# A patch tower with attention and experts: the normalisation of the 36 patch rows moved from DVE to ACT

### What does this kernel compute?

```python
pe = jax.lax.conv_general_dilated(pixel_values, conv_w, (PS, PS), 'VALID', ...)
red = grid.mean(axis=(3, 5))...          # mean of the 9 patches of a window
q = _ln(red, la_ln_q_g, la_ln_q_b) @ la_wq
kv = _ln(win, la_ln_kv_g, la_ln_kv_b) @ la_wkv      # every patch row, 256 -> 512
attn = jax.nn.softmax(jnp.einsum('bhnd,bhnkd->bhnk', q * scale, k_), axis=-1)
local_out = red + agg @ la_proj_w + la_proj_b
...
def _ln(x, g, b):
    mu = jnp.mean(x, axis=-1, keepdims=True)
    xc = x - mu
    var = jnp.mean(xc * xc, axis=-1, keepdims=True)
    return xc * jax.lax.rsqrt(var + 1e-05) * g + b
```

### What was edited?

The step XH leaves the list of DVE and enters that of ACT, which computes scale times input plus bias in one pass. The scale is the reciprocal root. The bias, minus mean times reciprocal root, is made by one more instruction of one column on Pool at the end of RS. The lists of all four engines are another order of the same steps, up to about the last window; the last lines of each list are the same. The orders below are cut.

```diff
 "act": """
-XE.0 P1.0 XE.1 CE.0 XE.2 CE.1 XE.3 HE.0 CE.2 XE.4 HE.1 KE.0 S1.0 CE.3 XE.5 KE.1 HE.2 CE.4 XE.6 CE.5 XE.7 KE.2 HE.3 CE.6 XE.8 KE.3 HE.4 C1.0 CE.7 XE.9
...
-KE.27 HE.28 CE.30 KE.28 XE.32 CE.31 XE.33 W3.2 CE.32 S7.2 XE.34 HE.29 S8b.2 S8a.2 KE.29 W5a.2 S8c.2 S8d.2 S9a.2 S9b.2 S1.3 HE.30 CE.33 XE.35 HE.31
-E0.0 KE.30 S10.2 CE.34 HE.32 KE.31 HE.33 KE.32 CE.35 W5b.2 S3.3 KE.33 HE.34 W7.2 E1.0 W1.3 KE.34 HE.35 E1.1 W2.3 E1.2 S7.3 KE.35 E1.3 S8a.3 S8b.3 L3.3
...
+XE.0 P1.0 XE.1 CE.0 XE.2 CE.1 XH.0 XE.3 XH.1 HE.0 CE.2 XE.4 KE.0 S1.0 CE.3 XH.2 XE.5 XH.3 HE.1 CE.4 XE.6 KE.1 HE.2 XH.4 CE.5 XE.7 KE.2 HE.3 XH.5 CE.6
...
+KE.29 XH.32 HE.30 XE.33 KE.30 HE.31 XE.34 CE.33 KE.31 HE.32 XH.33 XE.35 CE.34 KE.32 XH.34 W5b.2 CE.35 S3.3 HE.33 XH.35 W7.2 E0.0 S10.2 KE.33 HE.34
+E1.0 W1.3 KE.34 HE.35 E1.1 W2.3 S7.3 E1.2 KE.35 S8a.3 E1.3 S8b.3 L3.3 S8c.3 S8d.3 S9b.3 S9a.3 W3.3 W5a.3 S10.3 W5b.3 S1.4 W7.3 X0.0 X1.0 S1.5 S3.4
...
 "pool": """
...
-CP.10 RS.6 CP.11 RA.7 RS.7 CP.12 RA.8 RM.0 RS.8 W0.0 RA.9 W2.0 RS.9 CP.13 CP.14 RA.10 RS.10 CP.15 S4a.0 S4b.0 RA.11 RS.11 CP.16 S6.0 RA.12 RS.12 RA.13
...
+RS.6 C2.0 RA.7 RS.7 CP.11 RA.8 RM.0 RS.8 W0.0 CP.12 W2.0 CP.13 RA.9 S4a.0 S4b.0 RS.9 RA.10 RS.10 CP.14 S6.0 RA.11 CP.15 CP.16 RS.11 RA.12 RS.12 RA.13
...
 "pe": """
...
-CB.31 XT.33 W3.2 S6.2 CA.32 XT.34 CB.32 S7.2 W4.2 HT.29 S8b.2 S8a.2 KV.29 W5a.2 S8c.2 S8d.2 W6.2 HT.30 CA.33 S1.3 CB.33 XT.35 S2a.3 HT.31 S2b.3 KV.30
-E0.0 CA.34 S10.2 HT.32 CB.34 KV.31 CA.35 S11.2 HT.33 KV.32 CB.35 W5b.2 S3.3 KV.33 S4.3 HT.34 W7.2 E1.0 W1.3 KV.34 S5.3 HT.35 E1.1 S6.3 W2.3 E1.2 S7.3
-KV.35 E1.3 S8a.3 S8b.3 S8c.3 E2.0 S8d.3 E2.1 E2.2 E2.3 W3.3 F.1 W4.3 F.3 W5a.3 F.1 W6.3 F.1 S10.3 W5b.3 S11.3 S1.4 W7.3 S2b.4 S2a.4 F.3 X1.0 F.1 X2.0
...
+S11.1 CA.31 S8a.2 CB.31 S8c.2 W3.2 S8d.2 W4.2 CA.32 W5a.2 CB.32 W6.2 HT.29 S8b.2 S1.3 KV.29 S2a.3 HT.30 S2b.3 XT.33 KV.30 CA.33 HT.31 XT.34 CB.33
+HT.32 KV.31 CA.34 XT.35 CB.34 KV.32 CA.35 W5b.2 CB.35 S3.3 HT.33 W7.2 S4.3 HT.34 E0.0 S10.2 KV.33 S11.2 E1.0 S5.3 W1.3 KV.34 S6.3 HT.35 E1.1 W2.3 S7.3
+E1.2 KV.35 S8a.3 E1.3 S8b.3 S8c.3 S8d.3 E2.0 E2.1 E2.2 E2.3 W3.3 F.1 W4.3 F.3 W5a.3 F.1 W6.3 F.1 S10.3 W5b.3 S11.3 S1.4 W7.3 S2b.4 S2a.4 F.3 X1.0 F.1
...
 "dve": """
-BS.0 XH.0 BS.1 XH.1 Z3.0 S1.0 BS.2 XH.2 BS.3 XH.3 Z5.0 BS.4 XH.4 C1a.0 BS.5 S2a.0 C1b.0 A1.0 BS.6 XH.5 A2.0 BS.7 S2b.0 XH.6 A3.0 XH.7 BS.8 W0.0 GM.0
...
-S2a.3 S2b.3 G2b.2 A1.3 XH.33 A2.3 BS.34 A3.3 XH.34 S11a.2 BS.35 W0.3 S11b.2 XH.35 W1.3 S4a.3 S4b.3 S5.3 S6.3 L0.3 L1.3 L2.3 S8.3 L3.3 G1b.3 G1.3 G3a.3
...
+BS.0 BS.1 Z3.0 S1.0 BS.2 BS.3 BS.4 BS.5 S2b.0 C1a.0 S2a.0 BS.6 C1b.0 A1.0 A2.0 Z4.0 A3.0 BS.7 BS.8 W0.0 W1.0 GM.0 Z5.0 S4a.0 BS.9 S4b.0 S5.0 BS.10
...
+L3.2 L4.2 S11a.1 S8.2 BS.30 W4.2 BS.31 W4b.2 G1b.2 S11b.1 W6.2 G3a.2 S1.3 BS.32 W5.2 G1.2 G3b.2 S2b.3 G2a.2 S2a.3 G2b.2 A1.3 BS.33 A2.3 BS.34 A3.3
+BS.35 W0.3 W1.3 S4a.3 S4b.3 S11a.2 S5.3 S11b.2 S6.3 L0.3 L1.3 L2.3 S8.3 L3.3 G1b.3 G1.3 G3a.3 E2.0 G3b.3 W4.3 G2a.3 W4b.3 G2b.3 W5.3 W6.3 S1.4 S11a.3
...
@@ -532,6 +532,11 @@
                         a.wait_ge(s["set_pe"], READY["vecs_T"])
                     a.wait_ge(s["conv_done"], i + 1)
                     a.copy(pe_sb[:, i % RING, :], pConv[:, 0:C]).then_inc(s["pe_ready"], 1)
+                elif kind == "XH":
+                    b = i % RING
+                    a.wait_ge(s["rstd_done"], i + 1)
+                    a.wait_ge(s["red_added"], i + 1)
+                    a.activation(pe_sb[:, b, :], pe_sb[:, b, :], ACT.Identity, scale=rsp[:, b:b + 1], bias=mvp[:, b, 0:1]).then_inc(s["xhat_done"], 1)
                 elif kind == "HE":
                     if i:
                         a.wait_ge(s["kv_done"], i)
@@ -726,7 +731,9 @@
                     g.wait_ge(s["stats_done"], i + 1)
                     if i >= RING:
                         g.wait_ge(s["xhat_done"], i + 1 - RING)
-                    rstd(rsp[:, i % RING:i % RING + 1], mvp[:, i % RING, 1:2]).then_inc(s["rstd_done"], 1)
+                    r = rsp[:, i % RING:i % RING + 1]
+                    link(rstd(r, mvp[:, i % RING, 1:2]))
+                    g.tensor_scalar(mvp[:, i % RING, 0:1], mvp[:, i % RING, 0:1], r, -1.0, ALU.mult, ALU.mult).then_inc(s["rstd_done"], 1)
                 elif kind == "T1":
                     g.wait_ge(s["tern_in"], 16)
                     link(g.tensor_copy(tw_f, tw_raw.bitcast(I32)))
@@ -1278,11 +1285,6 @@
                     v.wait_ge(s["pe_ready"], i + 1)
                     link(v.bn_stats(bnp[:, i % RING, :], pe_sb[:, i % RING, :]))
                     v.bn_aggr(mvp[:, i % RING, :], bnp[:, i % RING, :]).then_inc(s["stats_done"], 1)
-                elif kind == "XH":
-                    v.wait_ge(s["rstd_done"], i + 1)
-                    v.wait_ge(s["red_added"], i + 1)
-                    v.tensor_scalar(pe_sb[:, i % RING, :], pe_sb[:, i % RING, :], mvp[:, i % RING, 0:1], rsp[:, i % RING:i % RING + 1],
-                                    ALU.subtract, ALU.mult).then_inc(s["xhat_done"], 1)
                 elif kind == "C1a":
                     v.wait_ge(s["bcs_in"], 16 * len(bc_names))
                     v.wait_ge(s["clstok_in"], 32)
```

More of the change, by code:

```diff
@@ L92 @@
     "act": """
-XE.0 P1.0 XE.1 CE.0 XE.2 CE.1 XE.3 HE.0 CE.2 XE.4 HE.1 KE.0 S1.0 CE.3 XE.5 KE.1 HE.2 CE.4 XE.6 CE.5 XE.7 KE.2 HE.3 CE.6 XE.8 KE.3 HE.4 C1.0 CE.7 XE.9
-S3.0 CE.8 HE.5 P2.0 C2.0 XE.10 KE.4 CE.9 XE.11 HE.6 KE.5 XE.12 CE.10 HE.7 KE.6 KE.7 HE.8 CE.11 XE.13 KE.8 W1.0 CE.12 XE.14 S7.0 HE.9 W2.0 KE.9 HE.10
-CE.13 S8b.0 L3.0 HE.11 KE.10 XE.15 CE.14 S8a.0 KE.11 XE.16 HE.12 S8d.0 CE.15 S9b.0 XE.17 HE.13 KE.12 S8c.0 CE.16 S9a.0 XE.18 KE.13 W3.0 CE.17 XE.19
-W5a.0 S10.0 CE.18 XE.20 W5b.0 S1.1 W7.0 W1.1 W2.1 HE.14 CE.19 XE.21 KE.14 HE.15 CE.20 XE.22 HE.16 KE.15 S3.1 KE.16 HE.17 CE.21 KE.17 HE.18 XE.23 KE.18
@@ L97 @@
-L3.1 CE.22 HE.19 XE.24 KE.19 HE.20 CE.23 XE.25 KE.20 HE.21 XE.26 S7.1 CE.24 W3.1 KE.21 S8a.1 S8d.1 S8c.1 W5a.1 S9b.1 S9a.1 S8b.1 HE.22 CE.25 XE.27
-KE.22 HE.23 S1.2 CE.26 XE.28 KE.23 W5b.1 S10.1 HE.24 W7.1 W1.2 KE.24 HE.25 W2.2 CE.27 HE.26 KE.25 XE.29 CE.28 KE.26 XE.30 S3.2 HE.27 L3.2 CE.29 XE.31
-KE.27 HE.28 CE.30 KE.28 XE.32 CE.31 XE.33 W3.2 CE.32 S7.2 XE.34 HE.29 S8b.2 S8a.2 KE.29 W5a.2 S8c.2 S8d.2 S9a.2 S9b.2 S1.3 HE.30 CE.33 XE.35 HE.31
-E0.0 KE.30 S10.2 CE.34 HE.32 KE.31 HE.33 KE.32 CE.35 W5b.2 S3.3 KE.33 HE.34 W7.2 E1.0 W1.3 KE.34 HE.35 E1.1 W2.3 E1.2 S7.3 KE.35 E1.3 S8a.3 S8b.3 L3.3
@@ L101 @@
-S8c.3 S8d.3 S9b.3 S9a.3 W3.3 W5a.3 S10.3 W5b.3 S1.4 W7.3 X0.0 X1.0 S1.5 S3.4 S3.5 S7.4 S8a.4 S8d.4 S8c.4 S8b.4 S9a.4 S9b.4 S7.5 S8a.5 S8d.5 S8c.5
-S8b.5 S9a.5 S10.4 S9b.5 S10.5
+XE.0 P1.0 XE.1 CE.0 XE.2 CE.1 XH.0 XE.3 XH.1 HE.0 CE.2 XE.4 KE.0 S1.0 CE.3 XH.2 XE.5 XH.3 HE.1 CE.4 XE.6 KE.1 HE.2 XH.4 CE.5 XE.7 KE.2 HE.3 XH.5 CE.6
+XE.8 HE.4 KE.3 XH.6 HE.5 CE.7 P2.0 C1.0 KE.4 XE.9 CE.8 XH.7 KE.5 HE.6 XE.10 C2.0 XH.8 KE.6 HE.7 S3.0 XE.11 CE.9 W1.0 KE.7 HE.8 XH.9 CE.10 W2.0 XE.12
+XH.10 KE.8 HE.9 CE.11 XE.13 KE.9 L3.0 HE.10 XH.11 XE.14 CE.12 S7.0 KE.10 XH.12 S8a.0 CE.13 S8d.0 XE.15 S9b.0 CE.14 XH.13 HE.11 S8b.0 W3.0 XE.16 S8c.0
@@ new lines @@
+XH.14 KE.11 S9a.0 HE.12 CE.15 XE.17 KE.12 HE.13 XH.15 S10.0 XE.18 CE.16 KE.13 W5a.0 XH.16 W5b.0 CE.17 HE.14 XE.19 W7.0 S1.1 CE.18 XH.17 XE.20 KE.14
+HE.15 XH.18 KE.15 HE.16 CE.19 XE.21 W1.1 KE.16 HE.17 XH.19 CE.20 W2.1 XE.22 S3.1 XH.20 KE.17 HE.18 XE.23 L3.1 CE.21 KE.18 HE.19 CE.22 XE.24 XH.21
+KE.19 HE.20 CE.23 KE.20 W3.1 XH.22 XE.25 XH.23 CE.24 W5a.1 XE.26 HE.21 XH.24 CE.25 KE.21 HE.22 XH.25 S1.2 CE.26 KE.22 HE.23 XH.26 S7.1 W5b.1 KE.23
+S8a.1 W7.1 HE.24 S8b.1 W1.2 KE.24 S8d.1 XE.27 S9b.1 S3.2 W2.2 HE.25 XE.28 CE.27 S8c.1 S9a.1 KE.25 HE.26 XH.27 XE.29 CE.28 KE.26 HE.27 XH.28 CE.29
@@ new lines @@
+XE.30 L3.2 KE.27 HE.28 XH.29 XE.31 S10.1 KE.28 CE.30 S7.2 XE.32 S8a.2 CE.31 W3.2 S8d.2 S8c.2 W5a.2 XH.30 S9b.2 S9a.2 CE.32 HE.29 XH.31 S8b.2 S1.3
+KE.29 XH.32 HE.30 XE.33 KE.30 HE.31 XE.34 CE.33 KE.31 HE.32 XH.33 XE.35 CE.34 KE.32 XH.34 W5b.2 CE.35 S3.3 HE.33 XH.35 W7.2 E0.0 S10.2 KE.33 HE.34
+E1.0 W1.3 KE.34 HE.35 E1.1 W2.3 S7.3 E1.2 KE.35 S8a.3 E1.3 S8b.3 L3.3 S8c.3 S8d.3 S9b.3 S9a.3 W3.3 W5a.3 S10.3 W5b.3 S1.4 W7.3 X0.0 X1.0 S1.5 S3.4
+S3.5 S7.4 S8a.4 S8d.4 S8c.4 S8b.4 S9a.4 S9b.4 S7.5 S8a.5 S8d.5 S8c.5 S8b.5 S9a.5 S10.4 S9b.5 S10.5
@@ L103 @@
 """,
     "pool": """
-T2.0 CP.0 CP.1 CP.2 RA.0 CP.3 RS.0 CP.4 RA.1 RS.1 CP.5 CP.6 RA.2 S1b.0 RS.2 T1.0 RA.3 RS.3 CP.7 CP.8 RA.4 RS.4 CP.9 S1a.0 RA.5 C1.0 RS.5 C2.0 RA.6
-CP.10 RS.6 CP.11 RA.7 RS.7 CP.12 RA.8 RM.0 RS.8 W0.0 RA.9 W2.0 RS.9 CP.13 CP.14 RA.10 RS.10 CP.15 S4a.0 S4b.0 RA.11 RS.11 CP.16 S6.0 RA.12 RS.12 RA.13
-RS.13 CP.17 RA.14 RS.14 CP.18 CP.19 RA.15 G3b.0 CP.20 RS.15 RA.16 RS.16 G2.0 CP.21 RA.17 RS.17 RM.1 W4.0 CP.22 W0.1 RA.18 RS.18 S1a.1 W2.1 S11.0 S1b.1
-CP.23 RA.19 RS.19 CP.24 RA.20 RS.20 S4a.1 RA.21 RS.21 CP.25 S4b.1 RA.22 CP.26 S6.1 RA.23 CP.27 CP.28 RS.22 RS.23 RA.24 RS.24 W4.1 G3b.1 RA.25 CP.29
@@ L109 @@
-RS.25 S1a.2 S1b.2 CP.30 G2.1 RA.26 RM.2 RS.26 W0.2 W2.2 RA.27 S11.1 CP.31 RA.28 RS.27 RS.28 CP.32 CP.33 S4b.2 RA.29 S4a.2 RA.30 CP.34 RA.31 CP.35
```

(44 more changed lines are left out.)

### What did one profiled run look like?

The page is one execution under the profiler, slowest core; times in us unless marked ns, Lnnn a source line. Parts: engine busy times, 40 slices in busy tenths (PEclk is TensorE's granted clock), DMA queues, the critical chain, the costliest instruction groups (busy, mean ns, idle before and its releaser), DMA issues.

```text
span 446.8 us, 7205 instructions
## 1 busy us (share of the span) xinstructions
PE 428.6 (96%) x2319; PEld 330.4 (74%) x2319; DVE 278.0 (62%) x641; ACT 154.5 (35%) x412; POOL 188.1 (42%) x304
## 2 busy tenths in 40 slices
PE   8999999999999999999999989999989989999995
PEld 7767776668776576776676677886684978899994
DVE  0324645796888587988786989866976223333322
ACT  2433463465544565444545511004400111111211
POOL 2464574348647574666635151125741300101011
PEclk9999999999999999999999999999998999999999
DMA  8998994040000000006000230000001959999990
...
DMA packets 36143, 56.28 MB, mean 126 GB/s; under 512 B 4559, under 2 KB 27311, under 8 KB 36112
## 3 DMA queue, kind: packets, MB, share of 16 engines
...
HBM read 50.57 MB, written 6.17 MB: 127 GB/s over the span
## 4 chain that ended last, share of the span: by engine, by line
PE 65%; DVE 19%; POOL 6%; DMA 3%; issue 3%; ACT 2%; SPq 0%; POOLq 0%; DVEq 0%; ACTq 0%
PE pConv L904 14%; PE pKV L826 13%; PE pM L826 8%; PE pM L1177 8%; PE pXm L890 3%; DMA sorted_rows<-pay,sloti 2%; PE pXm L1165 2%; DVE att L1226 2%; PE pHT L832 2%; DVE prod L1225 2%; PE pXl L1165 2%; PE pHT L1165 2%; PE pConv L1165 2%; DVE o L1274 2%; PE pXm L863 2%
## 5 line engine op out<-in xcount | busy, mean ns | idle before, releaser
L904 PE MATMUL pConv<-cwT,xTm 128*128 128x256 f32 x288 | 74.2, 381 | 0.5 <-ACT vecT L556 0.5
L826 PE MATMUL pKV<-la_wkv,xhT 128*128 128x512 f32 x144 | 67.8, 593 | 0.0
L904 PEld LDWEIGHTS pConv<-cwT,xTm 128*128 128x128 f32 x288 | 50.6, 190 | 11.7 <-issue 6.8
...
L1177 PE MATMUL pM<-arena,kv 128*128 128x256 f32 x192 | 43.6, 380 | 0.2
L826 PEld LDWEIGHTS pKV<-la_wkv,xhT 128*128 128x128 f32 x144 | 26.0, 190 | 19.0 <-issue 18.0
L1177 PEld LDWEIGHTS pM<-arena,kv 128*128 128x128 f32 x192 | 35.5, 190 | 5.0 <-issue 0.6
L708 POOL COPY xp<-arena 128x588 f32<-128x588 f32 x36 | 26.7, 746 | 27.4 <-PE pXl L890 19.9
L540 ACT ACTIVATE xhT<-pHT,vecT 128x128 f32<-128x128 f32 x72 | 29.1, 456 | 26.0 <-PE pKV L826 14.4
L719 POOL TENSOR_TENSOR red_sum<-red_sum,pe_sb 128x256 f32<-128x256 f32 x32 | 25.6, 800 | 27.2 <-ACT pe_sb L534 27.2
L944 PE MATMUL pXm<-w_qkv,cst 128*128 128x128 f32 x280 | 34.4, 275 | 0.0
L944 PEld LDWEIGHTS pXm<-w_qkv,cst 128*128 128x128 f32 x280 | 33.3, 192 | 1.2 <-issue 1.0
...
## 6 DMA issues: line engine op xcount, KB each, us to landing
...
arena<-in_x SPq DMA_DIRECT2D x6, 1764.0 KB, 11.0
...
w_qkv<-in_L_attn_W_qkv SPq DMA_DIRECT2D x1, 768.0 KB, 11.4
...
```

What stands on the lines that cost most here:

```text
L826: ins = pe.matmul(dst, lhs(k), w[:, k, n0:n1], start=(k == 0), stop=(k == KC - 1))
L904: ins = pe.matmul(pConv[:, 0:C], l, cwT[0:k, c, :], start=(c == 0), stop=(c == NCH - 1))
L1177: ins = pe.matmul(yb[b][:, 0:C], hT[:, c, :], w2b[b][:, c, :], start=(c == 0), stop=(c == FC - 1))
```

### How fast was the old version?

| | |
|---|---|
| time, median of 3 runs | 449.66 us |
| time of the profiled execution | 448.87 us |
| span of the profiled execution | 446.8 us |
| PE busy | 428.6 us, 96% |
| DVE busy | 278.0 us, 62% |
| ACT busy | 154.5 us, 35% |
| Pool busy | 188.1 us, 42% |
| granted clock of PE | 0.995 of full speed |

### What was predicted before the run?

TensorE was taken to bound the patch stage. From 449.7 us, 1.3 us of TensorE's waits and stalls and 1.1 us around the last window were subtracted, giving 447.3 us, range 444.6 to 450.6.

### Faster or slower?

The edit cost 0.99% of the run time.

The changed kernel takes 453.79 us, median of 4 runs (453.55 to 456.07); the kernel before took 449.80 us beside it, median of 4 (449.43 to 450.21). The ratio over all four runs, the long one among them, is 1.0099, 95% interval 1.0070 to 1.0128: slower by some 4 us. One execution in the experiments, of 495.98 us, had a mean granted clock of 0.851, against 0.98 or more in all others, and is left out of its comparison.

The account below looks back on a forecast made before the run.

Parts of the forecast that it names:

- TensorE sets the time of the patch stage, and its matmuls stay: Patch stage, 20 to 262 us: TensorE hardly idles and its matmuls are unchanged, so most of DVE's saving can't return.
- DVE sheds 18.6 us; ACT gets some 17 us, Pool 11 us: Per engine: DVE loses 36 instructions of 520 ns; ACT gains 36 of about 474 ns, Pool 36 of about 304 ns.
- A patch's path grows by 0.3 us on Pool, which six buffers cover: Each patch's path to its transpose: about 0.3 us longer on Pool, which the ring of six buffers should cover.
- 1.3 us come back from TensorE's waits on DVE: Patch stage, 25 to 262 us: part of TensorE's recorded waits on DVE plus some hidden short stalls, worth 1.3 us.
- About 1 us comes back around the last window, as the last normalisations and older tokens' work no longer queue ahead of it on DVE: From 240 us on DVE: three normalisations (1.6 us) and older tokens' work leave the last window's queue, worth about 1 us.
- The strongest way to the other side: ACT's PSUM copies queue behind normalisations waiting for Pool: 36 patches at 0.1 us, 3.6 us, about 452 us; chance slower 0.18.

Follow-up runs that it names:

- second profile of the changed kernel: The changed kernel run once more without further edits, beside the kernel before: 453.52 us, ratio 1.0079; the granted clock did not fall in its trace.

### Why was the prediction wrong?

The forecast was 447.3 us, in a range of 444.6 to 450.6; it is 453.8 us, slower and not faster.

The main cause is one place in ACT's list (each engine works its own list in order). The normalisation of patch 11 waits there for a one-column offset instruction of Pool, which takes 2.19 us in place of 0.27 because DVE's 2.56 us multiply of two SBUF inputs began before it; the PSUM copies behind it wait along, and TensorE stands for 2.0 us. With Pool's instructions for that patch put ahead of two packings of pixels, and nothing else changed, that wait of TensorE is gone and the kernel takes 451.55 us in place of 453.52: 2.0 of its 3.3 us over the kernel before, which took 450.18 us beside them. With only ACT's normalisation of that patch put behind the three copies, the offset still takes 2.19 us, TensorE's wait is gone too, and the kernel takes 452.30 us. So 2.0 of the 3.3 us are shown to hang on this one place, and the rest is not traced to single steps.

Point by point:

- *TensorE sets the time of the patch stage, and its matmuls stay.* Right. TensorE's busy time rose by 1.5 us in the profile in which the clock fell and by 0.3 us in the second, and the result was decided by what it waited for.
- *DVE sheds 18.6 us; ACT gets some 17 us, Pool 11 us.* DVE's busy time fell by 17.2 us. The ACT instruction takes 600 ns and not 474 ns, 21.6 us in all: I read its price from one that takes only its scale from a tile and reads PSUM. That ACT's busy time rose by 17.5 us, near the forecast, is luck: successive instructions of ACT overlap (that of patch 11 ends at 85.54 us, the next starts at 85.45). The trace before had the better rows: a 128x256 pass from SBUF to SBUF takes 420 ns there with no one-column operand and 508 ns with one; with two it now takes 600. The Trainium skill, page "ScalarE: Activation LUTs", section "What ACT_TABLE_LOAD costs", gives about 93 ns more for each operand that is one column of a tile, and an estimate by its figures for such an instruction of 256 columns is 585 ns. The trace agrees within 15 ns, and its steps are 88 and 92 ns. The 36 offset instructions of Pool take 12.0 us; Pool's busy time rose by only 7.6 us, as its packings (24.5 for 26.7 us), its sums of rows (23.8 for 25.6 us) and some roots take less than before. These sizes did not decide it: ACT is busy 38% of the span.
- *A patch's path grows by 0.3 us on Pool, which six buffers cover.* This step failed. The buffers cover the data, but not the order: ACT works its list in sequence, and there the normalisation is in front of copies that TensorE needs at once. On DVE the same wait (16.6 us in all, before) stood in front of statistics and attention, and TensorE waited 1.3 us for DVE. On ACT it is 24.5 us, and TensorE's waits on ACT grew from 0.2 to 4.1 us. Nor is it always 0.3 us, as the 2.19 us one shows.
- *1.3 us come back from TensorE's waits on DVE.* The waits on `xh` and `agg` of 1.3 us fell to 0.2 us, so this step held in size. What it gave was lost again to the waits on ACT.
- *About 1 us comes back around the last window, as the last normalisations and older tokens' work no longer queue ahead of it on DVE.* It didn't. From the start of the first expert on TensorE to the scatter it took 345.0 - 238.2 = 106.8 us before and 349.2 - 242.4 = 106.8 us in the second profile of the changed kernel. The last window's multiply on DVE came 0.5 us earlier in this stretch, and what follows it took 0.5 us longer (92.5 for 92.1 us). From 260 to 280 us DVE is as busy as before.
- *The strongest way to the other side*, that ACT's copies out of PSUM queue behind a normalisation that waits for Pool, was this very mechanism, at 452 us. But it was put as 0.1 us on each of 36 patches, when it comes as one wait of 2.0 us and three of 0.4 to 0.9 us, and its chance was put at 0.18 at most.

With Pool's instructions for patch 11 moved as said and two swaps in ACT's list, which put two other pieces of work that TensorE needs ahead of the normalisations of patches 35 and 32, two more of the waits on ACT are gone, and the kernel takes 450.96 us against 449.96 before, ratio 1.0024. In its profile the first expert begins 0.6 us later than before, the last window's multiply 0.9 us later (253.9 for 253.0 us) and the scatter 1.4 us later (346.4 for 345.0 us). Which steps of the new order this remainder belongs to wasn't tried.

How the loss divides between the move and the lists is not settled. With the move alone in the old lists the kernel took 465.11 us, with the new lists and DVE normalising 452.43 us; the two don't add up to 453.8 us, and that each list suits only the division of work it was made for is the likely reason, but not shown. In both kernels the places of the normalisations were chosen once and not searched. With the places tried, the new lists make good most of what the move costs in the old ones, and leave it 3 to 4 us short.
